# Position sums stored token by token and copied for two heads at once

## What was changed

WT is stored with the token as the outer axis and the head as the inner one. Even heads write U into the first half of its PSUM bank, odd heads into the second; after an odd head one ScalarE copy and one VectorE subtraction move the position sums of both. The semaphores of WT count pairs. GpSimd copies q of the next batch behind heads 1, 5, 9 (before: 3, 7, 10) and places the key sums behind 7, 11, 11 (before: 8, 9, 11).

```diff
-COPY_Q, PLACE_REL = (3, 7, 10), (8, 9, 11)
+COPY_Q, PLACE_REL = (1, 5, 9), (7, 11, 11)
...
+def two_heads(t):
+
+    return t.rearrange("p (r s) -> p r s", r=2)
...
-        WT = [sb(f"WT{f}", [3 * REL, HALF, S], F32R) for f in range(2)]
+        WT = [by_head(sb(f"WT{f}", [3 * REL, S, HALF], F32R)) for f in range(2)]
...
                     if h in PLACE_REL and b.exists(1):
-                        place_rel(b.after(1), PLACE_REL.index(h))
+                        for j in range(THIRDS):
+                            if PLACE_REL[j] == h:
+                                place_rel(b.after(1), j)
...
                 act.wait_ge(pv_done, b.at(H, h + 1))
-                act.activation(WT[h // HALF][0:2 * REL, h % HALF, :], u_bank[DH:OUT, 0:S],
-                               ACT.Copy).then_inc(wt_hi_ready, 1)
+                if h % 2 == 1:
+                    pair = slice(h % HALF - 1, h % HALF + 1)
+                    act.activation(by_token(WT[h // HALF][0:2 * REL, pair, :]), by_token(two_heads(u_bank[DH:OUT])),
+                                   ACT.Copy).then_inc(wt_hi_ready, 1)
                 act.activation(OT[b.par][DH * (h % 2):DH * (h % 2) + DH, h // 2, :],
-                               u_bank[0:DH, 0:S], ACT.Copy).then_inc(ot_ready, 1)
+                               u_bank[0:DH, (h % 2) * S:(h % 2) * S + S], ACT.Copy).then_inc(ot_ready, 1)
...
-                dve.wait_ge(wt_hi_ready, b.at(H, h + 1))
-                w = WT[h // HALF]
-                high_low(dve, w[2 * REL:3 * REL, h % HALF, :], u_bank[DH:DH + REL, 0:S],
-                         w[0:REL, h % HALF, :]).then_inc(wt_ready, 1)
+                if h % 2 == 0:
+                    return
+                dve.wait_ge(wt_hi_ready, b.at(PAIRS, h // 2 + 1))
+                w, pair = WT[h // HALF], slice(h % HALF - 1, h % HALF + 1)
+                high_low(dve, by_token(w[2 * REL:3 * REL, pair, :]), by_token(two_heads(u_bank[DH:DH + REL])),
+                         by_token(w[0:REL, pair, :])).then_inc(wt_ready, 1)
...
                 wait(pe_, ot_ready, b.at(H, h))
-                wait(pe_, wt_ready, b.at(H, h))
+                if h % 2 == 0:
+                    wait(pe_, wt_ready, b.at(PAIRS, h // 2))
                 pe_.wait_ge(pt_lo_ready, b.at(H, h + 1))
-                p, U = b.par, u_bank[:, 0:S]
+                p, U = b.par, u_bank[:, (h % 2) * S:(h % 2) * S + S]
...
                     if j == 0:
-                        pe_.wait_ge(wt_ready, b.at(H, HALF * (f + 1)))
+                        pe_.wait_ge(wt_ready, b.at(PAIRS, HALF // 2 * (f + 1)))
```

## What the kernel has to compute

```python
iv = np.clip(dv, -max_rel, max_rel) + max_rel + 1      # row distance of two tokens
ih = np.clip(dh, -max_rel, max_rel) + max_rel + 1      # column distance
qkv = (x @ qkv_w.T).reshape(b, n, 3, HEADS, HEAD_DIM).transpose(2, 0, 3, 1, 4)
attn = jnp.einsum('bhqd,bhkd->bhqk', q, k) * scale
attn = attn + jnp.einsum('bhqd,qkd->bhqk', q, tab_kv[iv] + tab_kh[ih]) * scale
attn = jax.nn.softmax(attn, axis=-1)
out = jnp.einsum('bhqk,bhkd->bhqd', attn, v)
out = out + jnp.einsum('bhqk,qkd->bhqd', attn, tab_vv[iv] + tab_vh[ih])
return out @ proj_w.T + proj_b
```

## Baseline

| | before |
|---|---|
| median time, us | 520.98 |
| profiled execution, time / span, us | 523.22 / 521.4 |
| TensorE (PE) busy | 479.7 (92%) |
| VectorE (DVE) busy | 379.6 (73%) |
| ScalarE (ACT) busy | 342.2 (66%) |
| GpSimd (POOL) busy | 239.0 (46%) |
| chain that ended last | PE 48%, DVE 26%, ACT 13%, issue 7% |
| `rel_values` matmuls (L1073) | 528, mean 257 ns, busy 54.9 us |
| PE idle before the transposes (L1053) | 16.8 us, 14.0 of it for DVE PT_lo |
| ACT copy bank to WT, 64x256 | 96 of 0.38 us |
| ACT near_hi, 128x512, token by token | 0.64 to 0.68 us |
| DVE near_lo, 128x512, token by token | 0.69 us |

### Profiler output for the unedited kernel

How to read it: one execution, slowest core, us unless ns; L and a number is a source line. 1 busy time by engine, 2 the same in 40 slices (tenths; PEclk the granted TensorE clock), 3 DMA queues, 4 the chain that set the end, 5 groups by cost and what they waited for, 6 DMA issues and landing times.

```text
span 521.4 us, 11973 instructions
## 1 busy us (share of the span) xinstructions
PE 479.7 (92%) x4448; PEld 449.4 (86%) x4448; DVE 379.6 (73%) x956; ACT 342.2 (66%) x926; POOL 239.0 (46%) x225
## 2 busy tenths in 40 slices
PE   4976898999999999999999999999998898799996
PEld 4966787988998999889988998899997787799996
DVE  5576657888888888888888887978798798632220
ACT  3546686787677858785877678777876767343431
POOL 3867645734744383448335742665366452000000
PEclk9999898999999999999999999999999899799999
DMA  8743021004000400120022002200223000000000
GB/s 216 126 74 107 1 39 25 3 1 62 1 3 1 62 1 3 16 47 2 2 32 31 2 3 33 30 1 2 35 30 106 1 3 1 0 16 16 31 31 31
DMA packets 14163, 15.99 MB, mean 31 GB/s; under 512 B 7581, under 2 KB 11876, under 8 KB 13892
## 3 DMA queue, kind: packets, MB, share of 16 engines
q1 hardware_dynamic: 13842, 14.80, 14.3%
q10 hardware_dynamic: 264, 0.43, 0.5%
HBM read 7.36 MB, written 2.36 MB: 19 GB/s over the span
## 4 chain that ended last, share of the span: by engine, by line
PE 48%; DVE 26%; ACT 13%; issue 7%; POOL 2%; DMA 2%; ACTq 1%; SPq 0%; DVEq 0%; POOLq 0%
PE bank L1024 13%; ACT P L699 6%; PE bank L1209 6%; PE bank L1150 6%; PE bank L1053 5%; DVE negmax L863 5%; DVE OT L665 4%; PE bank L1043 4%; PE bank L1079 4%; DVE PT_lo L186 4%; PE bank L1073 3%; DVE hn L838 3%; PE bank L1066 2%; DVE k_lo L186 2%; DVE WT L186 2%
## 5 line engine op out<-in xcount | busy, mean ns | idle before, releaser
L537 POOL TENSOR_TENSOR P<-P,rden 128x512 f32<-128x512 f32 x96 | 99.2, 1043 | 176.6 <-DVE rden L868 176.6
L699 ACT ACTIVATE P<-bank,negmax 128x256 f32<-128x256 f32 x192 | 89.3, 471 | 17.9 <-DVE negmax L863 16.5
L708 ACT ACTIVATE PT_hi<-bank 128x512 fp32r<-128x512 f32 x96 | 57.4, 598 | 56.9 <-PE bank L1053 56.7
L665 DVE TENSOR_TENSOR OT<-bank,OT 64x225 f32<-64x225 f32 (+2 forms) x224 | 84.7, 378 | 5.4 <-PE bank L1073 0.5
L1053 PE MATMUL bank<-ident,P 128*128 128x128 f32 x384 | 62.6, 286 | 16.8 <-DVE PT_lo L186 14.0
L186 DVE TENSOR_TENSOR PT_lo<-bank,PT_hi 128x512 fp32r<-128x512 f32 x96 | 65.2, 679 | 11.0 <-ACT PT_hi L708 10.7
L1053 PEld LDWEIGHTS bank<-ident,P 128*128 128x128 f32 x384 | 41.8, 143 | 29.0 <-issue 16.8
L863 DVE TENSOR_REDUCE negmax<-bank 128x2 f32<-128x512 f32 x96 | 61.5, 682 | 6.0 <-PE bank L1043 5.9
L1066 PE MATMUL bank<-PT_hi,V_hi 128*128 128x256 f32 x192 | 61.7, 321 | 3.0 <-ACT OT L717 1.1
L1024 PE MATMUL bank<-x_hi,wa_hi 128*128 128x256 f32 x192 | 56.0, 301 | 3.3 <-DVE x_lo L186 3.3
L1073 PE MATMUL bank<-WT,val_sb 96*64 96x90 f32 (+1 forms) x528 | 54.9, 257 | 0.4
(11 more groups left out here) (112 smaller groups left out, 1304.5 us busy)
## 6 DMA issues: line engine op xcount, KB each, us to landing
rel_whole<-rel_stage SPq DMA_DIRECT2D x32, 96.0 KB, 3.4
rel_whole<-rel_stage SPq DMA_DIRECT2D x28, 90.0 KB, 2.9
out<-OT SPq DMA_DIRECT2D x8, 192.0 KB, 2.0
raw_sb<-in_qkw SPq DMA_DIRECT2D x3, 384.0 KB, 8.3
raw_sb<-in_qkw SPq DMA_DIRECT2D x6, 192.0 KB, 8.1
val_raw<-in_val_rel SPq DMA_DIRECT2D x3, 264.0 KB, 5.7
pw_sb<-in_proj_w SPq DMA_DIRECT2D x1, 576.0 KB, 5.3
rel_whole<-in_w SPq DMA_DIRECT2D x1, 576.0 KB, 4.2
```

The source lines that it names most:

```text
L537: pool.tensor_tensor(P[h % 3][:], P[h % 3][:], rden[:, h % 4, :].unsqueeze(2).to_broadcast([128, TC, S]), ALU.mult).then_inc(probs_scaled, 1)
L665: ins = eng.tensor_tensor(dst, src, dst, ALU.add)
L699: ins = act.activation(P[h % 3][:, t, :], score_bank[h % 2][:, t * S:t * S + S], ACT.Exp, bias=negmax[:, h % 4, t:t + 1], accum_out=den[:, ...
L708: act.activation(PT_hi[h % 2][:], pt_bank[:, :].rearrange("p (k q) -> p k q", k=TC), ACT.Copy).then_inc(pt_hi_ready, 1)
```

## Forecast, written ahead of the run

The prediction took TensorE as the limit in the steady batches: 8.4 us plus about 4.5 us off its WT matmuls, 12 to 13 us, of which 10 counted, so 521 - 10 = 511 us, range 505.5 to 517.

## On the chip

Slower: a run takes 2.0% more time than it did.

The changed kernel takes 531.94 us (median of 4 runs, 529.86 to 533.34) against 520.75 us for the kernel before in the same comparison: 1.0195 times as long, 95% interval 1.0162 to 1.0228. It is 11.2 us slower, where 10 us faster was forecast. A difference between two changed kernels that were not measured together is therefore uncertain by 1 to 2 us; where it matters, the distance of each to its own kernel before is given too.

A forecast was written before the change was run, and what follows sets the result against it.

The forecast's parts named there:

- gain slack rather than time: WT copies per pair: two 422 ns VectorE subtractions become one of about 0.69 us, two 0.38 us ScalarE copies one of about 0.65.
- 48.68 of 50 us busy: Steady batches, 300 to 350 us: TensorE busy 48.68, VectorE 42.58, ScalarE 36.88, so TensorE was taken as the limit.
- The saving on reads: Position-sum matmuls reading WT: 35 ns off each of 240 (8.4 us), 15 to 20 off 272 (about 4.5): 12 to 13 us.
- The forecast of 511 us: Whole kernel: 10 of the 12 to 13 us saved on TensorE reach the end, 521 - 10 = 511 us; faster 0.92.
- a small loss was forecast: GpSimd's moved work: frees a pair's second scaling, for which TensorE hardly waited; may delay head 8's scaling some 0.5 us per batch.
- The feared delay of head 8's scaling: First key-sum placement, behind head 7: some 0.5 us per batch; at worst 2.3 us in seven batches. Chance of slower: 0.03.

## Review

### Why the prediction was wrong

**The step that failed: the copies "gain slack rather than time".** The prediction priced the paired copy and subtraction rightly (0.65 and 0.69 us), compared them with the sum of two single ones (0.76 and 0.84), and took them for a saving on engines that do not set the pace. It put the wait of the even head's product for them at nothing. What counts is not their sum but the time from the odd head's product to the next even head's, which in this kernel may not start until U's bank has been read. Before, one head's copy and subtraction stood there (0.38 and 0.42 us); now those of two heads do (0.64 and 0.69), since the even head's share has been put off until then. From the start of ScalarE's copy to the next product it went from 0.94 to 1.47 us (medians of 47 pairs of heads), and TensorE's idle time before these products from 3.0 to 24.0 us. That is more than the 10.8 us that its quicker `rel_values` matmuls save.

**This is the main cause, and shortening the two operations alone undoes it.** With everything of the change in place, but only half of the tokens moved by both operations in seven of eight batches, the distance is 0.97 us and the kernel takes 513.0 us. With only ScalarE's copy shortened it is 1.24 us and 521.6 us. The change itself: 1.47 us and 531.9 us. With OT copied ahead of WT, nothing left out, it is 1.85 us from the first copy on (0.40 for OT and 1.45) and 554.4 us. Per pair, a delay of 0.27 us cost 0.20 us (8.6 us over 42 pairs), and one of 0.23 us cost 0.25 to 0.29 (10.4 us between the medians, 12.0 when each is taken over its own kernel before). With OT first a delay of 0.38 us cost 0.44 to 0.47 us (20.9 or 22.5 us over 48 pairs), but in that run the granted clock was lower too, 0.966 on average against 0.984: of the 25 us between the two profiled executions about 15 are idle time of TensorE, the rest the same matmuls at the lower clock. So most of a delay here reaches the end. That VectorE's subtraction, and not the copy to OT, is the last thing the product waits for is seen in all 47 pairs of the changed kernel: it ends 0.10 us (median) before the product starts, the OT copy 0.42 us.

**There was no slack to gain, and the trace of before had said so.** In 33 of 47 pairs the product started 0.93 or 0.94 us after the WT copy's start, 0.10 us after VectorE's subtraction, that is as soon as the copies allowed. We read this as a loop (scores, maximum, exponentials, the two copies, product, and scores again) that was as tight as TensorE's own work. The prediction took "48.68 of 50 us busy" as proof that TensorE was the limit. That figure is an average and contains the modelled overlap of matmuls, so it does not tell whether a product waits. After the change, in a slower kernel, it is 46.44.

**The saving on reads was real and nearly as large as forecast, but most of it did not reach the end.** TensorE's `rel_values` matmuls take 10.8 us less busy time, against 12 to 13 forecast. The 102-column ones cost 36 ns less (97 to 61, medians), where 35 was taken; the 90-column ones 7 ns less (64 to 57), where 15 to 20 was taken. With the pairing already made, adding the token layout brings only 2.6 us (537.8 to 535.3): the idle time before the product grows from 21.4 to 24.0 us. When the copies are short as well, the kernel is 9.4 us faster than before (513.0 us). GpSimd's side work accounts for 2.3 to 3.4 of them, so 6 to 7 us would be left for the reads; this is an estimate, since that run also moves less data on ScalarE and VectorE. The forecast of 511 us was, in effect, that of a kernel whose copies had kept their length.

**Both halves of the change carry the fault.** The pairing alone takes 537.8 us (+16.1), with twice the columns moved ahead of the product (0.595 us for the copy, 0.69 for the subtraction). The token layout alone takes 544.0 us (+22.3), with each head's copy slowed from 0.38 to 0.65 us and its subtraction from 0.42 to 0.62. Together, with GpSimd as before, they take 535.3 us (+13.5), less than either: the pair writes two neighbouring values at a time, 512 columns in 0.64 us, and the quicker reads are kept. The prediction had seen the strided write only in near_hi's rows, which also write two heads at once, and so had no price for one alone.

**GpSimd was a gain where a small loss was forecast.** Moved alone, its side work makes the kernel 3.4 us faster (518.3 against 521.8). The feared delay of head 8's scaling is real but small. In the kernel before, this scaling starts 0.08 us after its divisor is ready. In the changed kernel it starts 0.8 us after, behind the first placement of the next batch's key sums, in six batches (once at 338.75 us, with the transposes that read it at 340.57), and TensorE does not wait for it. With the side work moved alone it is 1.9 us, and TensorE's idle time before these transposes grows from 0.3 to 2.6 us over all batches. What the prediction missed is larger: the copies of q no longer run beside VectorE's normalisation, whose operations drop from 1112 to 374 ns on average, and TensorE's idle time before the transposes of head 3 falls from 5.1 to 0.7 us.

**What stays open.** With U in two banks and three for the side tiles the slower copies cost 22.3 us as well, although the product no longer waited for them; there TensorE waited for VectorE's additions to OT instead, and the granted clock was lower (0.955 and 0.966 on average). How much of the changed kernel's loss would remain if a ninth bank allowed both was not measured. With OT copied first, at equal load of VectorE and ScalarE, TensorE's idle time before the product grows from 24.0 to 40.0 us, so the product's wait costs time by itself. How the token layout alone divides its 22.3 us between this wait and the longer work of the two engines was not separated.

### What to carry to other kernels

Before merging two small operations into a bigger one, ask what waits for the later of them: the merged one moves the first one's time to behind the second's. If a product is waiting there, the saved overhead does not make up for it: here 0.12 us per pair on ScalarE and 0.15 on VectorE were saved, and the product came 0.53 us later. Measure the distance from the releasing copy to the waiting matmul in the timeline of before; if it is the same to a few hundredths of a microsecond in most repetitions (33 of 47 here), expect no slack on that path, however busy the matmul engine looks. When a layout is changed for its reader, price the writer at the number of neighbouring elements that it really writes.

### What the runs showed of the hardware

Writes: ScalarE put 256 values per partition, each 24 bytes from the last, in 0.647 us, 512 values in neighbouring pairs in 0.640, and 512 contiguous ones in 0.595. VectorE took 0.624 us for 256 at 24 bytes, 0.422 for 256 contiguous, and 0.69 for 512 either way. So 256 single values took 1.7 times as long as contiguous ones on ScalarE (0.647 against 0.382) and 1.5 times on VectorE; pairs took 7% longer on ScalarE and no longer on VectorE.

The Trainium skill, page "SBUF — State Buffer", in its note on cachelines (section "Door 1: The DMA port swizzle"), says that SBUF has 16-byte lines, that consecutive accesses within one run at full bandwidth, and that at least two hits in a line are needed for it. These rows agree: two neighbouring 4-byte values per line are nearly free, one is not. The reads of WT by TensorE fit too: 97 ns (median) for 102 columns that lay 1,024 bytes apart, 61 ns with six in a row.

VectorE's hn operation, from SBUF to SBUF, lasted 1.20 to 1.32 us in the ten cases that ran beside GpSimd's copies of q between 110 and 440 us, and 374 ns on average once these were moved. The same page of the Trainium skill, section "Who interferes with whom", calls the port pair that VectorE and GpSimd share an exclusive lock: the later one blocks. The trace agrees in that one engine pays: two hn operations took 2.43 us at 311.41 us beside copies from 311.46 to 313.7, and 0.66 us after the move, while the copies took 1.1 to 1.2 us each either way. Which of the two engines came first is not clear from the recorded starts.

TensorE's granted clock: in the kernel after it stayed at the higher level (2.4 GHz) from 57 to 412 us. With OT copied first, where TensorE idled longer before each pair's product (40.0 us in all instead of 24.0), it was at the lower one (1.2 GHz) from 300.5 to 307.3 us and in three more stretches between 82 and 249 us, and the mean fell from 0.984 to 0.966.
